# Two streams of four PSUM banks become four streams of two, with half-array matmuls, transposed values and elementwise work on GpSimd

## The chip, the core and the metric

The kernel runs on one core of one Trainium2 chip. Such a core has TensorE (matmul), VectorE, ScalarE, GpSimd and SyncE (which only issues transfers), an on-chip memory of 128 partitions (SBUF), and eight banks of 512 float32 per partition (PSUM) into which matmuls write. Each engine runs its own instructions in the order in which the program wrote them, and engines wait for one another on semaphores. The metric is the device time of one execution in microseconds (us).

## The reference

For 16 batches of 256 tokens by 128 features, in float32:

```python
x = x + layernorm(attn(layernorm(x)))        # 8 heads of 64, one shared k and v head
x = x + layernorm(ffn(layernorm(x)))         # DEPTH = 2 layers of the following

# attn: q and k l2-normalised, softmax over all 256 keys
sim = einsum('bhid,bjd->bhij', q, k); out = einsum('bhij,bjd->bhid', softmax(sim), v)
return layer_norm(out @ Wout, out_norm_g)

# one layer
h = shift_token(x)                           # second 64 features come from the token before
q, k, v = split(h @ wqkv, 3)                 # 8 heads of 64 each
q, k = rotary_xpos(l2norm(q) * qs, l2norm(k) * ksc)
o = local_attention(q, k, v)                 # key j of query i: i - 64 <= j <= i
x = x + o @ wo
h = shift_token(x); h = (h - mean) / sqrt(var + 1e-5) * ln_g + ln_b
a, g = split(h @ w1 + b1, 2)
x = x + (a * gelu(g)) @ w2 + b2
```

## The kernel before

A batch is two tiles `t` of 128 tokens. Two batches are worked on at once (`STREAMS = 2`, `s` is the stream, `k` the round, eight rounds), each with its own buffers and with four of the eight PSUM banks (`ps[s]`, called `B4`). Each engine's part of a batch is a generator that yields between steps: `attention_block` (the global attention), then for each layer `l` `layer_attention` and `layer_ffn`, then `last_norm`. A string of digits per engine in `TURNS`, read by `run_streams` and `interleave`, says whose step comes next; the second stream runs a part of a batch behind the first. That string is the whole order; nothing is decided at run time except how long a wait lasts.

Every matmul here with float32 inputs is two passes through the array, each a weight load and a stream of columns, so the profile counts two of each; a transpose (also run on TensorE, against `ident`) and a bf16 matmul are one pass.

In `layer_attention` TensorE projects `shT` (the shifted, transposed input) with `wqkv_s` to q, k and v (`project`, line 894), VectorE forms the rotary products (lines 665 and 666), sums them (`rotary_sum`, line 677) and applies the inverse norms `rn` (`normed_qk`, line 647), which GpSimd raises to the power -0.5 (line 355). q and k are transposed (line 809) and copied to SBUF by ScalarE. `kT` has all 128 partitions for each head: the head's 64 rows hold k and the other 64 hold zeros, so a score matmul contracts over 128 rows of which 64 are zero. Scores are made for a unit of two heads and one tile (`scores`, lines 926 and 930): a bf16 matmul adds the mask, then one matmul per head, over 128 keys in tile 0 and 192 in tile 1. VectorE takes the negated maximum (line 700), ScalarE the exponential with its sum (line 480), TensorE transposes the probabilities (`turn`, line 947), VectorE (line 729) and ScalarE (line 468) copy them in turn, and `values` (line 960) holds the 128x128 transposed probabilities as weights and streams 64 columns of v past them. `normed_out` (line 706) divides by the sums, `turn_out` transposes the result and `out_projection` multiplies by `wo`.

In `attention_block` a head's scores are four passes of 256 columns (line 860) and its values eight passes (line 873), with the scores of the next head made while a head's exponentials run. In `layer_ffn` two shift matrices on TensorE (lines 1003 and 1005) make the token shift.

## Time and profile before

| | us |
|---|---|
| median of three runs | 1478.1 (1477.15 to 1478.28) |
| the profiled execution | 1480.0 |
| its span, first to last instruction | 1478.2 |
| TensorE matmul, busy | 1321.5 |
| VectorE, busy | 973.4 |
| ScalarE, busy | 801.5 |
| GpSimd, busy | 367.2 |

The granted clock of TensorE was 0.981 of full speed on average. Busy times of TensorE are those of pipelined instructions: a matmul's recorded duration includes the time that its last columns take to leave the array, in which the next one is already running, so consecutive starts, not durations, tell its pace. The span in 40 slices shows TensorE at 0.8 to 0.9 or more in every slice but the first and the one but last, so there is no stage in which another engine takes its place for long.

### The profile page before, as it was taken

To read this page: it belongs to the slowest core of one execution; us is meant where nothing else is said; L and a number is where in the kernel's file an instruction comes from. 1 tells how busy PE (TensorE), PEld (TensorE's weight loads), DVE (VectorE), ACT (ScalarE), POOL (GpSimd) and SP (SyncE) were. 2 spreads that over 40 slices of the span, in tenths; PEclk is the share of its full clock that TensorE was granted. 3 is DMA by queue.
4 is the path that set the end of the run, shared out by engine and by line. 5 is a ranking of instruction groups with operands and counts; after the bars stand their busy time and mean duration, and the time that the engine had idled before them with its cause. 6 is when DMAs were issued, how large, how long until landed. Compare 5 with 4: busy or idle time off the path is not lost.

```text
span 1478.2 us, 23248 instructions
## 1 busy us (share of the span) xinstructions
PE 1321.5 (89%) x8600; PEld 1098.3 (74%) x8600; DVE 973.4 (66%) x2524; ACT 801.5 (54%) x2146; POOL 367.2 (25%) x213
## 2 busy tenths in 40 slices
PE   3989989899898998989989998999989999898987
PEld 2877778777777777877867777777778677687776
DVE  2387755876567665677656776577765777558774
ACT  1456644566446663566545665446644566445662
POOL 3133212322122222222222222222312223113320
PEclk9999999999999999999999999999999999999998
DMA  4000000000000000000000000000000000000000
GB/s 133 4 5 1 1 5 8 4 1 1 8 5 4 1 1 8 4 5 1 1 8 5 5 1 5 4 8 1 1 4 8 5 1 1 4 5 1 1 1 8
DMA packets 15330, 10.35 MB, mean 7 GB/s; under 512 B 3397, under 2 KB 14321, under 8 KB 15217
## 3 DMA queue, kind: packets, MB, share of 16 engines
q1 hardware_dynamic: 15217, 8.86, 2.1%
q8 instruction: 69, 1.13, 0.3%
q14 instruction: 44, 0.36, 0.1%
HBM read 6.76 MB, written 2.10 MB: 6 GB/s over the span
## 4 chain that ended last, share of the span: by engine, by line
PE 51%; DVE 28%; POOL 7%; ACT 7%; issue 6%; SPq 1%; DVEq 0%; POOLq 0%; ACTq 0%
PE ps L860 7%; PE ps L873 6%; PE ps L894 6%; PE ps L930 5%; DVE t L665 5%; PE ps L1016 5%; DVE t L666 4%; POOL rn L355 4%; PE ps L809 4%; DVE qk L647 4%; PE ps L960 3%; PE ps L826 3%; DVE ss L670 3%; PE ps L947 2%; PE ps L1026 2%
## 5 line engine op out<-in xcount | busy, mean ns | idle before, releaser
L355 POOL TENSOR_TENSOR rn<-ss,halfpow 128x16 f32<-128x16 f32 x64 | 236.4, 3694 | 561.5 <-DVE ss L672 561.5
L480 ACT ACTIVATE pb<-ps,nmax 128x192 f32<-128x192 f32 (+1 forms) x512 | 196.9, 392 | 145.3 <-DVE nmax L700 127.6
L960 PE MATMUL ps<-v,pT 128*128 128x64 f32 x1536 | 200.9, 267 | 0.0
L960 PEld LDWEIGHTS ps<-v,pT 128*128 128x128 f32 x1536 | 196.3, 192 | 1.0
L894 PE MATMUL ps<-wqkv_s,shT 128*128 128x512 f32 x384 | 179.7, 604 | 3.9 <-ACT shT L434 3.7
L930 PE MATMUL ps<-kT,qT 128*128 128x192 f32 (+1 forms) x1024 | 181.4, 302 | 0.0
L335 POOL TENSOR_TENSOR rstd<-arg,halfpow 128x2 f32<-128x2 f32 x96 | 66.9, 697 | 458.9 <-DVE arg L557 354.0
L700 DVE TENSOR_REDUCE nmax<-ps 128x2 f32<-128x256 f32 (+1 forms) x256 | 123.7, 487 | 52.5 <-PE ps L930 46.2
L930 PEld LDWEIGHTS ps<-kT,qT 128*128 128x128 f32 x1024 | 155.5, 192 | 3.2
L947 PE MATMUL ps<-ident,pb 128*128 128x128 f32 x768 | 130.0, 278 | 9.6 <-DVE pT L729 3.7
L860 PE MATMUL ps<-qT,kT 128*128 128x256 f32 x512 | 133.2, 386 | 5.1 <-ACT kT L417 5.1
L873 PEld LDWEIGHTS ps<-v,pb 128*128 128x128 f32 x1024 | 131.9, 193 | 6.5 <-ACT pb L425 1.8
L873 PE MATMUL ps<-v,pb 128*128 128x128 f32 x1024 | 135.0, 278 | 0.0
L425 ACT ACTIVATE pb<-ps 128x512 f32<-128x512 f32 x128 | 76.6, 599 | 99.4 <-PE ps L860 99.3
L947 PEld LDWEIGHTS ps<-ident,pb 128*128 128x128 f32 x768 | 89.2, 144 | 51.0 <-issue 41.2
L809 PE MATMUL ps<-ident,qk 128*128 128x128 f32 x640 | 93.8, 281 | 29.8 <-DVE qk L647 16.3
L665 DVE TENSOR_TENSOR t<-ps,tab 128x512 f32<-128x512 f32 x128 | 87.6, 684 | 46.6 <-ACT sq L440 46.6
L894 PEld LDWEIGHTS ps<-wqkv_s,shT 128*128 128x128 f32 x384 | 67.9, 190 | 67.7 <-issue 61.2
L860 PEld LDWEIGHTS ps<-qT,kT 128*128 128x128 f32 x512 | 91.4, 194 | 25.9 <-issue 11.5
L926 PE MATMUL ps<-maskb,identb 128*128 128x256 bf16 (+1 forms) x256 | 77.5, 303 | 36.8 <-ACT kT L456 36.8
L729 DVE COPY pT<-ps 128x512 f32<-128x512 f32 (+1 forms) x128 | 71.0, 555 | 56.5 <-PE ps L947 56.5
L440 ACT ACTIVATE sq<-ps 128x512 f32<-128x512 f32 x128 | 69.5, 595 | 71.3 <-PE ps L894 71.3
(106 smaller groups left out, 2290.1 us busy)
## 6 DMA issues: line engine op xcount, KB each, us to landing
xin<-in_L_attn_x_dram SPq DMA_DIRECT2D x16, 128.0 KB, 2.1
out_dram<-fin SPq DMA_DIRECT2D x16, 128.0 KB, 1.8
wqkv_s<-in_L_ffn_wqkv_dram SPq DMA_DIRECT2D x1, 1536.0 KB
sq<-in_L_ffn_w_dram SPq DMA_DIRECT2D x1, 682.0 KB
wo_s<-in_L_ffn_wo_dram SPq DMA_DIRECT2D x1, 512.0 KB
sq<-in_mask_dram SPq DMA_DIRECT2D x1, 256.0 KB
rot<-in_rot_dram SPq DMA_DIRECT2D x1, 256.0 KB
wq_s<-in_L_attn_Wq_dram SPq DMA_DIRECT2D x1, 256.0 KB
```

The source lines that it names most:

```text
L355: pool.tensor_tensor(rn[s][:, t, :], ss[s][:, t, :], halfpow[:, 0:2 * HEADS], ALU.pow).then_inc(rn_ready[s], 1)
L480: ins = act.activation(pb[s][2 * t + u % 2][:, e, keys(t)], B4[:, u % 2, :].rearrange("p (e n) -> p e n", e=2)[:, e, keys(t)], ACT.Exp, bi ...
L665: dve.tensor_tensor(dst[0], half, cs, ALU.mult)
L700: dve.tensor_reduce(nmax[s][:, u, :], sc, AX_X, ALU.max, negate=True).then_inc(mx_ready[s], 1)
L809: ins = pe.transpose(dst[:, c * P:(c + 1) * P], src[:, c * P:(c + 1) * P], ident[:, :])
L860: ins = pe.matmul(B4[:, hd % 2, kb * TOK:(kb + 1) * TOK], kT[s][:, hd % 2, 0, kb * P:(kb + 1) * P], qT[s][:, hd // 2, :], start=True, stop ...
L873: ins = pe.matmul(B4[:, 2 + t, cols], pb[s][hd % 2][:, kb, t * P:(t + 1) * P], v1[s][:, kb, :], start=(kb == 0), stop=(kb == TILES - 1))
L894: return pe.matmul(B4[:, bank, :], shT[s][:, t * P:(t + 1) * P], wqkv_s[l][:, part * INNER:(part + 1) * INNER], start=True, stop=True)
L926: pe.matmul(sc[:, :, kk], identb[:, :], maskb[:, t, kk].unsqueeze(1).broadcast_to([P, 2, kk.stop - kk.start]), start=True, stop=False)
L930: ins = pe.matmul(sc[:, e, kk], qT[s][:, hd // 2, t * P:(t + 1) * P], kT[s][:, hd % 2, hd // 2, kk], start=False, stop=(e == 1))
L947: ins = pe.transpose(B4[:, 2, (e * nb + b) * P:(e * nb + b + 1) * P], pb[s][2 * t + u % 2][:, e, b * P:(b + 1) * P], ident[:, :])
L960: ins = pe.matmul(B4[:, 3, hd * DH:(hd + 1) * DH], pT[s][u % 2][:, e, b, :], v8[s][:, b, hd * DH:(hd + 1) * DH], start=(b == 0), stop=(b = ...
```

## The change

The kernel is rewritten around four streams (four rounds) of two banks each (`BK`). What each engine computes for a batch changes as follows.

- `kT` holds k without the zeros. A layer's score matmuls contract over the 64 rows of one head, so the two heads of a pair use the two row halves of the array and write to different banks `e`. Tile 0 gives 8 matmuls of 128 columns, tile 1 gives 16 with 64 queries as weights and 128 keys as columns, in the two column halves. The global attention's scores use row halves in the same way. The mask is added by one bf16 matmul of 512 columns per bank.
- In a layer the values hold v (128 keys by 64 columns) as weights and stream the transposed probabilities, so the output comes out transposed and `turn_out` goes from the layers. Tile 1 needs v of keys 64 to 191 as one block (`vm`), which SyncE copies within SBUF by two transfers.
- The token shift of the feed-forward part is two transfers within SBUF (`hs`), not matmuls.
- The rotary sum and the division of the probabilities by their sums are done by GpSimd, the latter before the transposes.
- Global values stream 65 columns, not 128, past the same weights. A pair of heads goes through scores, exponentials, values and division before the next pair starts.
- Squares of q and k are one ScalarE instruction of 1024 columns; k is copied whole. Buffers share memory (`ta`, `tb`, `tc`).
- SyncE has an order string too. All five are new.

```diff
-STREAMS = 2
+STREAMS = 4
...
-        kT = per_stream(lambda s: sb(f"kT{s}", [P, 2, PAIRS, TOK]))
...
-        ps = per_stream(lambda s: ctx.enter_context(nc.psum_tensor(f"ps{s}", [P, 4, 512], F32)))
+        kT = per_stream(lambda s: sb(f"kT{s}", [P, PAIRS, TOK]))
...
+        v8 = [b[:, 0, :].rearrange("p (t n) -> p t n", t=TILES) for b in tb]
+        vm = [b[:, 1, 0:INNER] for b in tb]
...
+        ps = per_stream(lambda s: ctx.enter_context(nc.psum_tensor(f"ps{s}", [P, 2, 512], F32)))
...
+                    yield
+                    sp.wait_ge(kv_sb[s], kv_sb.at(k, 1 + l * TILES + 1))
+                    sp.wait_ge(qk_rot[s], qk_rot.at(k, l * TILES + 1))
+                    for e in range(2):
+                        sp.dma_start(vm[s][half(e), :], v8[s][half(1 - e), e, :]).then_inc(s_dma[s], 16)
+                def layer_ffn(l):
+                    yield
+                    sp.wait_ge(h_ready[s], h_ready.at(k, 1 + 2 * l))
+                    sp.dma_start(hs[s][1:P, :, :], h[s][0:P - 1, :, 64:128]).then_inc(s_dma[s], 16)
+                    sp.dma_start(hs[s][0:1, 1, :], h[s][P - 1:P, 0, 64:128]).then_inc(s_dma[s], 16)
...
+                        pool.wait_ge(qk_t[s], qk_t.at(k, j))
+                        pool.tensor_tensor(t1[s][:, t, :], t1[s][:, t, :], t2[s][:, t, :],
+                                           ALU.add).then_inc(qk_rot[s], 1)
...
+                    for t in range(TILES):
+                        for e in range(2):
+                            yield
+                            pool.wait_ge(rs_ready[s], rs_ready.at(k, 2 * (l * TILES + t) + e))
+                            probs = pb[s][:, t, e, :, :]
+                            pool.tensor_tensor(probs, probs,
+                                               rsm[s][:, t, e, :].unsqueeze(2).broadcast_to([P, PAIRS, P]),
+                                               ALU.mult).then_inc(pn_ready[s], 1)
...
+                        act.activation(sq[s][:, 0:2 * INNER].rearrange("p (a n) -> p a n", a=2), BK[:, :, :],
+                                       square).then_inc(sq_ready[s], 1)
...
-                            ins = act.activation(kT[s][rows(e), e, :, t * P:(t + 1) * P], k_ps[rows(e)], copy)
-                        ins.then_inc(qkT_sb[s], 1)
...
+                                ins = act.activation(pb[s][:, t, e, c, :], BK[:, e, cols(c)], ACT.Exp,
+                                                     bias=nmax[s][:, t, e, c:c + 1],
+                                                     accum_out=psm[s][:, t, e, c:c + 1])
...
+                        act.activation(pT[s][:, 0, :, :], BK[:, t, :].rearrange("p (c n) -> p c n", c=PAIRS),
+                                       copy).then_inc(pT_act[s], 1)
...
+                        link(dve.reciprocal(sums, head[:, :, :, DH]))
+                        dve.tensor_tensor(
+                            o[s][:, :, cols(c)].rearrange("p t (e d) -> p t e d", e=2), head[:, :, :, 0:DH],
+                            sums.unsqueeze(3).broadcast_to([P, TILES, 2, DH]), ALU.mult).then_inc(ao_sb[s], 1)
...
+                        dve.tensor_tensor(t1[s][:, t, :].rearrange("p (a h d) -> p a h d", a=2, d=DH), halves, cs,
+                                          ALU.mult)
+                        for part in range(2):
+                            turned = BK[:, part, :].rearrange("p (h b d) -> p h b d", b=2, d=DH // 2)[:, :, ::-1, :]
+                            sn = (tab[l][:, t, part, 1, :].rearrange("p (b d) -> p b d", b=2)
+                                  .unsqueeze(1).broadcast_to([P, HEADS, 2, DH // 2]))
+                            ins = dve.tensor_tensor(
+                                t2[s][:, t, part * INNER:(part + 1) * INNER]
+                                .rearrange("p (h b d) -> p h b d", b=2, d=DH // 2), turned, sn, ALU.mult)
+                        ins.then_inc(qk_t[s], 1)
...
-                    def rotary_sum(t):
-                        dve.wait_ge(qk_t[s], qk_t.at(k, l * TILES + t))
-                        dve.tensor_tensor(t1[s][:, t, :], t1[s][:, t, :], t2[s][:, t, :],
-                                          ALU.add).then_inc(qk_rot[s], 1)
...
-                        dve.tensor_tensor(
-                            o[s][:, t, :].rearrange("p (h d) -> p h d", d=DH),
-                            B4[:, 3, :].rearrange("p (h d) -> p h d", d=DH),
-                            rsm[s][:, t, :].unsqueeze(2).broadcast_to([P, HEADS, DH]),
-                            ALU.mult).then_inc(o_sb[s], 1)
...
+                        dve.reciprocal(rsm[s][:, t, e, :], psm[s][:, t, e, :]).then_inc(rs_ready[s], 1)
...
+                        dve.tensor_copy(pT[s][:, 1, :, :],
+                                        BK[:, 1 - t, :].rearrange("p (c n) -> p c n", c=PAIRS)).then_inc(pT_dve[s], 1)
...
-                        for kb in range(TILES):
-                            ins = pe.matmul(B4[:, hd % 2, kb * TOK:(kb + 1) * TOK],
-                                            kT[s][:, hd % 2, 0, kb * P:(kb + 1) * P], qT[s][:, hd // 2, :],
-                                            start=True, stop=True)
-                        ins.then_inc(as_ps[s], 1)
...
-                                ins = pe.matmul(B4[:, 2 + t, cols], pb[s][hd % 2][:, kb, t * P:(t + 1) * P],
-                                                v1[s][:, kb, :], start=(kb == 0), stop=(kb == TILES - 1))
...
+                        else:
+                            pe.wait_ge(ao_sb[s], ao_sb.at(k, c - 1))
+                        for b in range(TILES):
+                            for e in range(2):
+                                ins = pe.matmul(BK[:, e, b * TOK:(b + 1) * TOK], kT[s][half(e), 0, cols(b)],
+                                                qT[s][half(e), c, :], start=True, stop=True)
+                                if b:
+                                    ins.then_inc(s_ps[s], 1)
+                        for e in range(2):
+                            yield
+                            pe.wait_ge(p_sb[s], p_sb.at(k, 2 * c + e))
+                            for t in range(TILES):
+                                to = (2 * t + e) * P
+                                for b in range(TILES):
+                                    ins = pe.matmul(BK[:, 0, to:to + DH + 1],
+                                                    pa[s][:, c % 2, e, b, cols(t)],
+                                                    vone[s][:, b, :], start=(b == 0), stop=(b == TILES - 1))
...
-                        pe.matmul(sc[:, :, kk], identb[:, :],
-                                  maskb[:, t, kk].unsqueeze(1).broadcast_to([P, 2, kk.stop - kk.start]),
-                                  start=True, stop=False)
-                        for e, hd in enumerate(heads):
-                            ins = pe.matmul(sc[:, e, kk], qT[s][:, hd // 2, t * P:(t + 1) * P],
-                                            kT[s][:, hd % 2, hd // 2, kk], start=False, stop=(e == 1))
-                        ins.then_inc(s_ps[s], 1)
...
+                    def masked(t):
+                        pe.wait_ge(qkT_sb[s], qkT_sb.at(k, turned_at(l, t, 1)))
+                        for e in range(2):
+                            pe.matmul(BK[:, e, :].rearrange("p (c n) -> p c n", c=PAIRS), identb[:, :],
+                                      maskb[:, t, :].unsqueeze(1).broadcast_to([P, PAIRS, P]),
+                                      start=True, stop=False)
...
+                    masked(0)
+                    for c in range(PAIRS):
...
+                            ins = pe.matmul(BK[:, e, cols(c)], qT[s][half(e), c, 0:P], kT[s][half(e), c, 0:P],
+                                            start=False, stop=(c == PAIRS - 1))
...
+                    for c in range(PAIRS):
+                        for w in range(2):
+                            for e in range(2):
+                                q0, k0 = P + w * WINDOW, WINDOW + w * WINDOW
+                                ins = pe.matmul(BK[half(w), e, cols(c)], qT[s][half(e), c, q0:q0 + WINDOW],
+                                                kT[s][half(e), c, k0:k0 + P],
+                                                start=False, stop=(c == PAIRS - 1))
...
-                        for e, hd in enumerate(heads):
-                            for b in blocks(t):
-                                ins = pe.matmul(B4[:, 3, hd * DH:(hd + 1) * DH], pT[s][u % 2][:, e, b, :],
-                                                v8[s][:, b, hd * DH:(hd + 1) * DH],
-                                                start=(b == 0), stop=(b == t))
...
+                    def turned_probs(t):
+                        j = l * TILES + t
+                        for e in range(2):
+                            if t == 0:
+                                pe.wait_ge(p_sb[s], p_sb.at(k, score_at(l, t + 1, e)))
+                            elif e:
+                                pe.wait_ge(oT_sb[s], oT_sb.at(k, TILES + j - 1))
+                            pe.wait_ge(pn_ready[s], pn_ready.at(k, 2 * j + e))
+                            bank = (e + t) % 2
+                            for c in range(PAIRS):
+                                ins = pe.transpose(BK[:, bank, cols(c)], pb[s][:, t, e, c, :], ident[:, :])
+                            ins.then_inc(pT_ps[s], 1)
...
+                    for c in range(PAIRS):
+                        for e in range(2):
+                            ins = pe.matmul(BK[half(e), 0, cols(c)], v8[s][:, 0, head_cols(c, e)],
+                                            pT[s][:, e, c, :], start=True, stop=True)
...
+                    pe.wait_ge(s_dma[s], 64 * (k * DEPTH + l) + 32)
+                    for c in range(PAIRS):
+                        for w, v in enumerate((vm[s], v8[s][:, 1, :])):
+                            for e in range(2):
+                                ins = pe.matmul(BK[half(e), 1, c * P + w * WINDOW:c * P + (w + 1) * WINDOW],
+                                                v[:, head_cols(c, e)], pT[s][:, e, c, half(w)],
+                                                start=True, stop=True)
...
-                        dst = B4[:, 3, t * 64:(t + 1) * 64]
-                        ins = pe.matmul(dst, shift[:, 0, :], h[s][:, t, 64:128], start=True, stop=(t == 0))
-                        if t:
-                            ins = pe.matmul(dst, shift[:, 1, :], h[s][:, t - 1, 64:128], start=False, stop=True)
...
+def steps_of(rounds, s, parts):
+    for k in range(rounds):
+        attention_block, layer_attention, layer_ffn, last_norm = parts(s, k)
+        yield from attention_block()
+        for l in range(DEPTH):
+            yield from layer_attention(l)
+            yield from layer_ffn(l)
+        yield from last_norm()
```

TensorE, in the middle of the program, one layer of one stream (`ps1`) from tile 1's scores to its values. Before:

```order
L926 MATMUL ps1<-maskb,identb 128x2x192
L930 MATMUL ps1<-kT1,qT1 128x192 x2
L960 MATMUL ps1<-v8_1,pT1_0 128x64 x4
L1016 MATMUL ps0<-actT0,w1_s 128x256 x4
L1016 MATMUL ps0<-actT0,w1_s 85x256 x2
L947 MATMUL ps1<-ident,pb1_2 128x128 x4
L960 MATMUL ps1<-v8_1,pT1_1 128x64 x4
L947 MATMUL ps1<-ident,pb1_3 128x128 x4
L960 MATMUL ps1<-v8_1,pT1_0 128x64 x4
```

Each unit of two heads has its mask, scores, transposes and values as separate rows, in four banks; work of the other stream (`ps0`) stands between them.

After, the same part of one stream (`ps3`) from tile 1's mask to tile 0's values:

```order
L853 MATMUL ps3<-maskb,identb 128x512 x2
L890 MATMUL ps3<-kT3,qT3 64x128 x16
L776 MATMUL ps2<-wo_s,qT2 128x128 x4
L966 MATMUL ps1<-w2_s,kT1 128x128 x2
L966 MATMUL ps1<-w2_s,hid2_1 128x128
L836 MATMUL ps0<-wqkv_s,xT0 128x512 x2
L906 MATMUL ps3<-ident,ta3 128x128 x4
L966 MATMUL ps1<-w2_s,kT1 128x128 x2
L966 MATMUL ps1<-w2_s,hid2_1 128x128
L906 MATMUL ps3<-ident,ta3 128x128 x4
L923 MATMUL ps3<-tc3,tb3 64x128 x8
```

A unit of two heads was scored, turned and multiplied, with the next unit behind it in its own banks; now all eight heads of a tile are scored in 16 instructions, and what stands between a stream's steps is work of three other streams.

GpSimd, in the middle of the program. Before:

```order
L335 TENSOR_TENSOR rstd0<-arg0,halfpow 128x2 x2
L355 TENSOR_TENSOR rn0<-ss0,halfpow 128x16 x2
L335 TENSOR_TENSOR rstd1<-arg1,halfpow 128x2 x2
L355 TENSOR_TENSOR rn1<-ss1,halfpow 128x16 x2
L335 TENSOR_TENSOR rstd0<-arg0,halfpow 128x2
L355 TENSOR_TENSOR rn0<-ss0,halfpow 128x16 x2
L335 TENSOR_TENSOR rstd1<-arg1,halfpow 128x2
L355 TENSOR_TENSOR rn1<-ss1,halfpow 128x16 x2
```

Only powers stand there, in turns of two or so per stream; none of them is left out or reshaped by the change.

After, GpSimd at the corresponding place, with the sums and multiplications (`ta`) of streams 1 to 3:

```order
L359 TENSOR_TENSOR ta2<-ta2,rsm2 128x512 x2
L348 TENSOR_TENSOR ta3<-ta3,tb3 128x1024
L359 TENSOR_TENSOR ta1<-ta1,rsm1 128x512
L352 TENSOR_TENSOR rn3<-ss3,halfpow 128x16
L359 TENSOR_TENSOR ta2<-ta2,rsm2 128x512
L328 TENSOR_TENSOR rstd1<-arg1,halfpow 128x2
L359 TENSOR_TENSOR ta2<-ta2,rsm2 128x512
L328 TENSOR_TENSOR rstd0<-arg0,halfpow 128x2
L359 TENSOR_TENSOR ta3<-ta3,rsm3 128x512 x4
L328 TENSOR_TENSOR rstd0<-arg0,halfpow 128x2
```

Between the powers there now stand sums of 1024 columns and multiplications of 512, and a power of one stream stands behind the multiplications of another.

## Rows read from the trace of the kernel before

**Rows 1.** Page, span and busy time of each engine, share of the span, instructions

```profile
span 1478.2 us, 23248 instructions
...
PE 1321.5 (89%) x8600; PEld 1098.3 (74%) x8600; DVE 973.4 (66%) x2524; ACT 801.5 (54%) x2146; POOL 367.2 (25%) x213
```

**Rows 2.** Busy time by stretch: us; PE, PEld, DVE, ACT, POOL, (x) instructions; clock; DMA

```profile
0.00:30.00 30.00, 9.53 (x34) 6.95 (x34) 6.47 (x37) 3.54 (x7) 7.38 (x22) 1.00 0.57 164
...
300.00:600.00 300.00, 273.85 (x1803) 228.78 (x1804) 196.16 (x508) 169.06 (x447) 72.33 (x39) 0.99 0.01 4
```

**Rows 3.** Instructions in order of time, TensorE, 699.8 to 707 us: start, us, what

```profile
699.80 3.65 PE L894 MATMUL ps<-wqkv_s,shT 128*128 128x512 f32 x8
703.28 0.60 PE L947 MATMUL ps<-ident,pb 128*128 128x128 f32 x4
703.72 0.33 PE L926 MATMUL ps<-maskb,identb 128*128 128x384 bf16 x1
703.88 0.81 PE L930 MATMUL ps<-kT,qT 128*128 128x192 f32 x4
704.53 1.00 PE L960 MATMUL ps<-v,pT 128*128 128x64 f32 x8
705.37 1.94 PE L894 MATMUL ps<-wqkv_s,shT 128*128 128x512 f32 x4
```

**Rows 4.** Chain that ended last, in order of time, 601 to 604 us: start, us

```profile
601.41 0.87 PE ps L860 x4
602.27 0.89 PE ps L873 x8
603.16 0.87 PE ps L860 x4
```

**Rows 5.** Groups by line and shape, TensorE: xcount | busy us, mean ns | idle before

```profile
L960 PE MATMUL ps<-v,pT 128*128 128x64 f32 x1536 | 200.9, 267 | 0.0
...
L947 PE MATMUL ps<-ident,pb 128*128 128x128 f32 x768 | 130.0, 278 | 9.6 <-DVE pT L729 3.7 <-ACT pb L480 1.5
```

**Rows 6.** Groups by line and shape, VectorE

```profile
L665 DVE TENSOR_TENSOR t<-ps,tab 128x512 f32<-128x512 f32 x128 | 87.6, 684 | 46.6 <-ACT sq L440 46.6
...
L677 DVE TENSOR_TENSOR t<-t 128x1024 f32<-128x1024 f32 x64 | 77.9, 1218 | 0.0
...
L700 DVE TENSOR_REDUCE nmax<-ps 128x2 f32<-128x384 f32 x128 | 69.9, 551 | 44.4 <-PE ps L930 44.4
...
L706 DVE TENSOR_TENSOR o<-ps,rsm 128x512 f32<-128x512 f32 x64 | 44.3, 692 | 2.2
L729 DVE COPY pT<-ps 128x512 f32<-128x512 f32 x64 | 44.0, 687 | 47.5 <-PE ps L947 47.5
```

**Rows 7.** Groups by line and shape, ScalarE

```profile
L456 ACT ACTIVATE kT<-ps 64x512 f32<-64x512 f32 x128 | 75.2, 588 | 4.9 <-PE ps L809 4.1
...
L468 ACT ACTIVATE pT<-ps 128x512 f32<-128x512 f32 x64 | 38.4, 600 | 24.1 <-PE ps L947 24.1
...
L499 ACT ACT_TABLE_LOAD x24 | 30.8, 1283 | 0.4
```

**Rows 8.** Groups by line and shape, GpSimd

```profile
L355 POOL TENSOR_TENSOR rn<-ss,halfpow 128x16 f32<-128x16 f32 x64 | 236.4, 3694 | 561.5 <-DVE ss L672 561.5
...
L324 POOL MEMSET kT<- 128x2048 f32 x2 | 3.6, 1812 | 0.0
```

**Rows 9.** Instructions in order of time, GpSimd, 613 and 642 us

```profile
613.50 3.81 POOL L355 TENSOR_TENSOR rn<-ss,halfpow 128x16 f32<-128x16 f32 x1 [8.61 <-DVE ss L672]
...
642.34 2.90 POOL L355 TENSOR_TENSOR rn<-ss,halfpow 128x16 f32<-128x16 f32 x1 [8.61 <-DVE ss L672]
```

**Rows 10.** Instructions in order of time, VectorE, the same two places

```profile
613.33 1.22 DVE L677 TENSOR_TENSOR t<-t 128x1024 f32<-128x1024 f32 x1
...
642.64 1.22 DVE L677 TENSOR_TENSOR t<-t 128x1024 f32<-128x1024 f32 x1
```

**Rows 11.** Page, DMA issues: xcount, KB each, us from issue to landing

```profile
xin<-in_L_attn_x_dram SPq DMA_DIRECT2D x16, 128.0 KB, 2.1
```

881 lines of the change are left out of this document (389 added, 492 removed).

## The prediction

> **What bounds the kernel now.** I read the page first, for who is busy: TensorE 1321.5 of 1478.2 us, VectorE 973.4, ScalarE 801.5, GpSimd 367.2 [rows 1]. The stretches come second, to see whether one stage differs: from 300 to 600 us TensorE is busy 273.85 of 300 us, as it is everywhere except at the start, where it works 9.53 of the first 30 us while the weights arrive [rows 2]. So there is one long steady part, and TensorE bounds it. Its recorded durations overlap, so the third view is its instructions in order of time, where starts give the pace. Eight passes of 512 columns take from 699.80 to 703.28, 0.435 us each; four transposes 0.44 us, 0.110 each; a bf16 mask of 384 columns 0.16; four passes of 192 columns 0.65, 0.163 each; eight value passes of only 64 columns 0.84, 0.105 each [rows 3]. In the chain four passes of 256 columns take 0.86 and eight of 128 take 0.89, so 0.215 and 0.111 [rows 4]. The reader is to see that 64 columns are no cheaper than 128: below 128 the pace is that of loading 128 weight columns, about 0.108 us.
>
> Now I count all 8600 passes [rows 1] by shape, from the loops of the code: 448 of 512 columns (195 us), 896 of 256 (194), 512 of 192 (83), the 256 bf16 masks at 0.16 and about 0.12 (36), and some 6460 of 128 or fewer (698). That is 1206 us, 0.816 of the span. The rest, 272 us, is the start, the end, and waits of TensorE for a stream's next operand.
>
> **TensorE, what goes, stays and comes.** Gone are the transposes of the layers' output (8 per batch and layer), a third of the transposes of probabilities (24 become 16, of the 768 in [rows 5]), and the shift matmuls. Of the 1536 passes of the values [rows 5] and the 1024 of the layer scores none stays as it is. Unchanged are the 448 passes of 512 columns (195), 384 of 256 in the feed-forward part (83), and 3712 transposes and passes at 0.108 (401), the global values among them: they go from 128 streamed columns to 65, which gains nothing by the reading above. The masks become 128 of 512 bf16 columns, 27 us at the 0.215 of 256 float32 columns, which matches 384 columns in 0.16. The fixed part is 706 us.
>
> The new part is half-array work: global scores 512 passes of 256 columns; layer scores 512 passes (tile 0) and 1024 with 64 weight columns (tile 1); values 512 with 64 weight columns (tile 0) and 1024 with 64 weights and 64 columns (tile 1). No row of before has a half array, so I bound it. **Upper end**: nothing overlaps and nothing is shorter; 512 x 0.217 + 3072 x 0.108 = 443 us. **Lower end**: passes in different halves run at the same time, and half the weight columns load in half the time; 55 + 28 + 28 + 28 + 14 = 153 us. **Between them**: columns of different halves overlap, but weights are loaded one after another, at 0.108 per 128 columns and 0.054 per 64: 55 + 55 + 55 + 28 + 55 = 249 us. I take the middle, because [rows 3] show the weight load as what sets the pace of every narrow pass, and nothing shows two loads at once. It can't be below nothing, since the passes must at least be issued.
>
> There are 192 groups of half-array work (four per batch and layer, four per batch in the global attention), so 384 changes between the whole array and halves. If the array must empty at a change, that exposes what a lone pass has beyond its pace, 278 - 108 ns = 0.17 us [rows 5], so 0 to 65 us; I take 30. TensorE's work is then 706 + 249 + 30 = 985 us, between 859 and 1214 at the ends (1206 before).
>
> The Trainium skill (TensorEngine Tiling, key properties) says that tiles load and multiply in parallel and that changing the mode drains the array. By its first half the sum would be 859 + 30 = 889, which is a rival below; by its second half the 30 would go towards 65.
>
> **VectorE.** The rotary sum goes: -78; it is 64 x 1218 ns [rows 6]. The maxima become 128 instructions of 512 columns in place of 256, 87 at the 684 ns of line 665 for 124 before (-37). The division of the output in the layers goes (-44, [rows 6], and -13 for its reciprocals), 128 small reciprocals come (+22). Copies of probabilities: 64 of 512 columns stay and 64 of 256 go (-27). Rotary products save the fixed part of 64 instructions (-10). Sum: 973 - 187 = 787 us.
>
> **ScalarE.** k is copied in 64 instructions, not 128 halves (-37 of 75.2), the smaller copies of probabilities go (-24), squares are 1024 columns at a time and two small copies trade (-6); the exponentials of 512 heads and tiles remain. Function tables are loaded 64 times in the order of the changed program, 48 before, at 1283 ns (+20) [rows 7]. Sum: 801 - 47 = about 755 us.
>
> **GpSimd.** 64 sums of 1024 columns and 128 multiplications of 512 come. GpSimd shows no such operation. Its fill of 2048 columns takes 1812 ns, 0.9 ns per column and one stream of data; its power takes 3694 ns for 16 columns, up to 230 ns per column [rows 8]. A sum is arithmetic of the fill's kind, not a power, so I take three streams of data, two read and one written: 2.7 ns per column, 2.7 and 1.35 us, 346 us in all. The low end is the fill's pace (0.9 and 0.45 us, 115 us); the high end, the power's, is 30 ms and rules itself out only by what it would mean. The Trainium skill (GPSIMD Engine Reference, performance versus the Vector engine) has 4497 ns for a sum of 2048 columns; by it the two would be 2.25 and 1.12 us and the sum 287 us.
>
> A power that starts 0.17 us behind VectorE's sum of two SBUF operands takes 3.81 us, and one that starts ahead of it takes 2.90, while the sum takes 1.22 either way [rows 9, 10]. So the two engines exclude each other for reads of this kind. Of the 64 powers nearly all are the long kind (mean 3694). With the sum gone the powers lose some 50 us: 367 - 50 + 346 = 663 us. The exclusion now turns round: a VectorE instruction with two SBUF operands (64 of 1.22 us, and about 80 small ones) can wait for a GpSimd sum. With GpSimd in new work 0.3 of the time and 1 us left on average, this is some 40 us on VectorE, for which it has room at 787 of 1200. The Trainium skill (SBUF — State Buffer, on the shared port pair) states such an exclusive lock, and adds VectorE's copies and scalar operations in fast modes to it; the trace agrees on the first. By its addition the cost to VectorE would be about 100 us, not 40, and still hidden.
>
> **Transfers.** The load of `x` lands after 2.1 us [rows 11]. The two copies of v start when v is in SBUF and are needed after both tiles' exponentials, over 10 us later: hidden. The shifted half is on the stream's path: 2.1 us in place of six passes (0.65), 1.5 us x 32 layers of all batches / 4 streams = 12 us if nothing covered it; three other streams do. Behind SyncE's waits stand transfers of other streams, x and output among them, needed late.
>
> **Sum.** All engines shrink alike: TensorE to 0.82 of before, VectorE 0.81, ScalarE 0.94; only GpSimd grows, to 0.55 of the new span. If TensorE fills 0.816 of the span as now, 985 / 0.816 = 1207 us. Two forces on that fill oppose each other: a stream has two banks, so that its matmuls, the copy of their result and the next matmuls stand in series; and there are four streams to fill the gap. I let them cancel, with a little for the second: 1200 us of span. The profiled execution is 1480.0 against a median of 1478.1, the difference doesn't matter here, and I forecast 1200 us, with 1130 to 1280 for a fill of 0.87 to 0.77.
>
> **Rivals.** (A) Halves overlap fully, weight loads too: 889 / 0.816 = 1090 us (1020 at a fill of 0.87). For it: the work is laid out in alternating halves. Against: no row shows it, and VectorE would be at 0.72 and begin to bound. (B) The change doesn't do what it says: float32 passes in halves don't overlap. 706 + 443 + 30 = 1179, over 0.816 is 1445 us, and 1355 at 0.87. For it: [rows 3], where less work in a pass brought no shorter pass. (C) The streams' chains bind. The whole work of a batch on all four engines is (985 + 787 + 755 + 663) / 16 = 199 us; with no other stream in the way four rounds take 800 us plus 26 for the start. At 1200 a batch may last 293 us, 94 of them behind other streams' work. A chain has some 185 steps between engines, so that is 0.5 us a step. If a step waits 0.75 us, the time is 26 + 4 x 338 = 1380. **Slower than before** it is from 363 us a batch on, that is 0.89 us a step, a fill of 985 / 1478 = 0.67. The place is `layer_attention`, where maxima, exponentials, reciprocal, GpSimd's multiplication and the transposes of one tile follow one another with both banks held; a power or sum of another stream standing ahead on GpSimd costs 2.7 to 2.9 us at a time. With 1 us a step it would be 26 + 4 x 384 = 1560.
>
> **Chances.** Forecast 0.45, A 0.20, B 0.15, C faster than before 0.12, C slower 0.08. The range for 8 in 10 goes from inside A to inside B and C, 1050 to 1410. A measurement of this kernel tells 0.2% from no change. Faster by more 0.90, within 0.2% 0.02 (B and C meet the old time in passing), slower 0.08.
>
> **What would show it.** The starts of the passes of one score group in tile 1: 32 passes in 1.7 us is the middle, 0.9 full overlap, 3.5 none. Busy VectorE near 787, ScalarE 755, GpSimd 663 (a sum 2.7 us, a multiplication 1.35). Wrong it is if TensorE idles in pieces of a microsecond waiting for GpSimd or ScalarE while no engine is above 0.75 (C), or if GpSimd's new operations are above 5 us each, since then it is itself the longest.

## The result, and the profile after

The changed kernel takes 1533.6 us (median of 4 runs, 1531.5 to 1534.8) beside 1478.1 us for the kernel before, a ratio of 1.0376 with a 95% interval of 1.0358 to 1.0394. It is slower by 3.8%; 1200 us was forecast.

The page of the changed kernel, busy times and then two of its rows of 40 slices, answers to [rows 1]:

```profile
span 1533.0 us, 21932 instructions
...
PE 1124.3 (73%) x8280; PEld 847.5 (55%) x8280; DVE 858.5 (56%) x2204; ACT 716.0 (47%) x1970; POOL 619.6 (40%) x412
...
PE   4996676657899575756799856765869976774765
...
PEclk9997788878899888788899877877879987896987
```

TensorE has less to do, as forecast: 1124 us busy, 197 fewer than before. But it is idle for 409 us of the span, before 157. No other engine is above 56%. The last row is new: the granted clock is under 0.9 of full in 29 of the 40 slices, 0.854 in the mean, where the kernel before had 0.981. The stretches answer to [rows 2]; in 300 to 600 us TensorE is busy 231 us where it was 274:

```profile
300.00:600.00 300.00, 231.23 (x1758) 175.14 (x1758) 179.50 (x474) 148.55 (x410) 126.06 (x80) 0.88 0.05 11
...
900.00:1200.00 300.00, 221.30 (x1616) 171.38 (x1612) 150.86 (x396) 140.25 (x379) 108.65 (x72) 0.81 0.04 9
```

What TensorE waited for (who waits, for whom: us in total, times, longest us), and under it the largest wait of VectorE:

```profile
PE ps L906 <- POOL ta L359: 105.6, 19, 10.6
PE ps L923 <- DVE tc L689: 101.6, 25, 7.4
PE ps L933 <- issue: 65.6, 22, 7.9
PE ps L761 <- DVE y L549: 30.5, 10, 7.5
```

```profile
DVE st L536 <- DMA hs<-h: 103.8, 30, 5.7
```

Three waits make up 273 of TensorE's 409 idle us. They are few and long, up to 10.6 us, and all lie in one place of `layer_attention`: the transposes of the probabilities behind GpSimd's multiplication (L906), the values behind the copy of those transposes (L923), and tile 1's values (L933), which come after them. ("Issue" stands where the profile names no releaser; in the place below, L933 starts 0.10 us after the copy at L689 ends.) VectorE stands 30 times, once for almost every layer of a batch, for the shifted half of `h`.

One such place, in order of time (start, us, engine, line; in brackets the idle time before it and who ended it):

```profile
718.91 1.82 PE L923 MATMUL ps<-tc,tb 128*64 128x128 f32 x16 [2.97 <-DVE tc L689]
...
721.57 0.63 PE L761 MATMUL ps<-ident,y 128*128 128x128 f32 x2
...
723.84 0.18 DVE L662 RECIPROCAL rsm<-psm 128x4 f32<-128x4 f32 x1 [4.19 <-ACT ta L461]
...
724.10 2.05 POOL L359 TENSOR_TENSOR ta<-ta,rsm 128x512 f32<-128x512 f32 x2 [3.67 <-DVE rsm L662]
...
726.29 1.09 PE L906 MATMUL ps<-ident,ta 128*128 128x128 f32 x4 [4.08 <-POOL ta L359]
727.42 0.69 DVE L689 COPY tc<-ps 128x512 f32<-128x512 f32 x1 [2.19 <-PE ps L906]
...
728.21 1.98 PE L933 MATMUL ps<-tc,tb 128*64 128x64 f32 x32 [0.83 <-issue]
...
730.12 3.31 PE L776 MATMUL ps<-wo_s,qT 128*128 128x128 f32 x16
...
733.48 1.89 PE L953 MATMUL ps<-xT,w_s 128*128 128x256 f32 x8
...
733.91 0.72 SPq L296 DMA_DIRECT2D hs<-h  x1
734.67 2.82 SPq L297 DMA_DIRECT2D hs<-h  x1
...
739.66 0.23 DVE L536 BATCH_NORM_STATS2 st<-h 128x6 f32<-128x64 f32 x1 [3.30 <-DMA hs<-h]
```

The next turn in TensorE's string after 722.2 us belongs to a stream whose multiplication isn't done. Behind it in the string stands L953 of another stream, a feed-forward part, whose operand was ready by 724.1: ScalarE copied it then, the one L484 of this stretch.

```profile
723.68 0.41 ACT L484 ACTIVATE xT<-ps 128x256 f32<-128x256 f32 x1
```

It runs only at 733.48. VectorE, ScalarE and GpSimd are busy 5.6, 4.9 and 5.4 us of the 17 us from 716 to 733, so the work that TensorE doesn't do isn't done elsewhere: all four stand idle for most of the stretch. The stretches from 700 to 716 and from 716 to 733 us, read as [rows 2]:

```profile
700.00:716.00 16.00, 11.73 (x98) 7.65 (x96) 10.88 (x32) 9.10 (x26) 10.86 (x8) 1.00 0.03 6
716.00:733.00 17.00, 9.17 (x72) 8.01 (x73) 5.62 (x17) 4.86 (x20) 5.42 (x4) 0.70 0.00 0
```

The granted clock, the third number from the end, is 1.00 in the first, where TensorE was kept busier, and 0.70 in the second, so part of that one ran at 1.2 GHz. What comes after the idle pieces is slow: sixteen passes of L776 take 3.31 us here and 2.05 at 762.61, L933 1.98 and 1.15 at 761.53. So these idle pieces are paid twice, as waits and as slower passes behind them.

Last, groups by line that answer to [rows 6, 8], the new GpSimd work and VectorE beside it:

```profile
L352 POOL TENSOR_TENSOR rn<-ss,halfpow 128x16 f32<-128x16 f32 x64 | 194.6, 3041 | 10.5 <-DVE ss L643 8.4
L348 POOL TENSOR_TENSOR ta<-ta,tb 128x1024 f32<-128x1024 f32 x64 | 153.3, 2396 | 197.1 <-DVE tb L636 197.1
L359 POOL TENSOR_TENSOR ta<-ta,rsm 128x512 f32<-128x512 f32 x128 | 143.6, 1130 | 156.8 <-DVE rsm L662 156.5
L650 DVE TENSOR_TENSOR ta<-ta,rn 128x1024 f32<-128x1024 f32 x64 | 84.6, 1323 | 0.0
...
L643 DVE TENSOR_SCALAR ss<-ss 128x16 f32<-128x16 f32 x64 | 48.4, 756 | 2.2
```

In the kernel before, the same operation as the last of these stood in line 672:

```profile
L672 DVE TENSOR_SCALAR ss<-ss 128x16 f32<-128x16 f32 x64 | 11.2, 175 | 2.2
```

### The profile page after: what moved, and what is told of

Its sections match the earlier page's. It is cut to its first block, busy times and chain, and to the rows that moved or that the text cites. A ratio compares the mean times of both kernels' runs of the same rounds, so it can differ in the third digit from the quotient of the medians.

```text
span 1533.0 us, 21932 instructions
## 1 busy us (share of the span) xinstructions
PE 1124.3 (73%) x8280; PEld 847.5 (55%) x8280; DVE 858.5 (56%) x2204; ACT 716.0 (47%) x1970; POOL 619.6 (40%) x412
## 3 DMA queue, kind: packets, MB, share of 16 engines
q8 instruction: 66, 1.08, 0.3%
## 4 chain that ended last, share of the span: by engine, by line
PE 43%; DVE 23%; DMA 9%; issue 8%; ACT 8%; POOL 5%; SPq 3%; POOLq 0%; DVEq 0%; ACTq 0%
DMA hs<-h 9%; PE ps L836 7%; PE ps L824 5%; PE ps L761 5%; PE ps L776 4%; ACT ta L461 4%; PE ps L953 4%; PE ps L933 3%; PE ps L923 3%; PE ps L814 3%; PE ps L906 3%; DVE tb L636 3%; DVE ta L630 3%; DVE y L549 2%; DVE st L536 2%
## 5 line engine op out<-in xcount | busy, mean ns | idle before, releaser
L348 POOL TENSOR_TENSOR ta<-ta,tb 128x1024 f32<-128x1024 f32 x64 | 153.3, 2396 | 197.1 <-DVE tb L636 197.1
L836 PE MATMUL ps<-wqkv_s,xT 128*128 128x512 f32 x384 | 212.8, 686 | 9.5 <-DVE tb L636 5.8
L461 ACT ACTIVATE ta<-ps,nmax 128x128 f32<-128x128 f32 x512 | 180.8, 381 | 73.3 <-DVE nmax L657 72.8
L359 POOL TENSOR_TENSOR ta<-ta,rsm 128x512 f32<-128x512 f32 x128 | 143.6, 1130 | 156.8 <-DVE rsm L662 156.5
L352 POOL TENSOR_TENSOR rn<-ss,halfpow 128x16 f32<-128x16 f32 x64 | 194.6, 3041 | 10.5 <-DVE ss L643 8.4
L906 PE MATMUL ps<-ident,ta 128*128 128x128 f32 x512 | 93.9, 321 | 117.2 <-POOL ta L359 105.6
L906 PEld LDWEIGHTS ps<-ident,ta 128*128 128x128 f32 x512 | 71.5, 166 | 143.3 <-issue 122.1
L824 PEld LDWEIGHTS ps<-vone,ta 128*128 128x128 f32 x1024 | 125.5, 196 | 14.5 <-issue 7.6
L824 PE MATMUL ps<-vone,ta 128*128 128x65 f32 x1024 | 128.7, 277 | 1.6 <-ACT ta L419 1.5
L923 PE MATMUL ps<-tc,tb 128*64 128x128 f32 x512 | 54.2, 378 | 101.6 <-DVE tc L689 101.6
L761 PE MATMUL ps<-ident,ta 128*128 128x128 f32 x672 | 109.9, 304 | 24.6 <-DVE ta L650 16.3
L953 PE MATMUL ps<-xT,w_s 128*128 128x256 f32 (+1 forms) x384 | 112.4, 430 | 4.1 <-DVE kT L713 3.1
L761 PEld LDWEIGHTS ps<-ident,ta 128*128 128x128 f32 x672 | 87.3, 158 | 49.2 <-DVE ta L650 25.0
L461 ACT ACTIVATION_READ_ACCUMULATOR ta<-ps,nmax 128x1 f32 x512 | 112.9, 221 | 0.0
L933 PE MATMUL ps<-tc,tb 128*64 128x64 f32 x1024 | 56.4, 293 | 69.3 <-issue 65.6
L923 PEld LDWEIGHTS ps<-tc,tb 128*64 128x64 f32 x512 | 43.6, 195 | 111.5 <-issue 110.2
```

Source lines behind the costliest of these rows:

```text
L348: pool.tensor_tensor(t1[s][:, t, :], t1[s][:, t, :], t2[s][:, t, :], ALU.add).then_inc(qk_rot[s], 1)
L352: pool.tensor_tensor(rn[s][:, t, :], ss[s][:, t, :], halfpow[:, 0:2 * HEADS], ALU.pow).then_inc(rn_ready[s], 1)
L359: pool.tensor_tensor(probs, probs, rsm[s][:, t, e, :].unsqueeze(2).broadcast_to([P, PAIRS, P]), ALU.mult).then_inc(pn_ready[s], 1)
L461: ins = act.activation(pb[s][:, t, e, c, :], BK[:, e, cols(c)], ACT.Exp, bias=nmax[s][:, t, e, c:c + 1], accum_out=psm[s][:, t, e, c:c + 1])
L761: ins = pe.transpose(dst[:, cols(c)], src[:, cols(c)], ident[:, :])
L824: ins = pe.matmul(BK[:, 0, to:to + DH + 1], pa[s][:, c % 2, e, b, cols(t)], vone[s][:, b, :], start=(b == 0), stop=(b == TILES - 1))
```

## The experiments

Two theories. **Order**: the instructions are cheaper, as forecast, but the written turns don't fit the new waits. Each engine takes the streams in the order of a fixed string (`TURNS`), and a turn whose operands are late holds all four streams. **Chains and instructions**: each stream's own chain has grown by the transfer, the multiplication and the port conflicts, and these cost in any order.

The first three runs keep the changed kernel's turns and take one suspect away each; the second adds to TensorE's string one step per layer, for the matmuls of the shift.

**No shift transfer.** The second half of `h` is used unshifted; both transfers and the wait go.

```diff
-                    sp.wait_ge(h_ready[s], h_ready.at(k, 1 + 2 * l))
-                    sp.dma_start(hs[s][1:P, :, :], h[s][0:P - 1, :, 64:128]).then_inc(s_dma[s], 16)
-                    sp.dma_start(hs[s][0:1, 1, :], h[s][P - 1:P, 0, 64:128]).then_inc(s_dma[s], 16)
...
-                    dve.wait_ge(s_dma[s], 64 * (k * DEPTH + l + 1))
...
```

> The changed kernel without the two transfers of the shifted half and the wait for them: the feed-forward part takes the second half of h unshifted, so the token shift is left out there. All else and every order string stay. Theory T (the time is lost because TensorE waits for long chains in a fixed order, and the shift transfer, 5.6 us from the residual to the statistics in the trace of the changed kernel, is the longest single step of a chain): 32 of these, shared by four streams, are 45 us of each stream's chain; the time falls by 60 to 140 us, to 1395 to 1475 us. Rival R1 (the transfer is covered by the three other streams, as the prediction had it): within 15 us of 1534. The mean granted clock, 0.854, rises under T.

Measured 1422.3 us (1421.8 to 1424.2), 111 less, at clock 0.883.

**The shift by three matmuls**, complete in what it computes:

```diff
+                    yield
+                    pe.wait_ge(h_ready[s], h_ready.at(k, 1 + 2 * l))
+                    for t in range(TILES):
+                        dst = BK[:, 0, t * 64:(t + 1) * 64]
+                        ins = pe.matmul(dst, shift[:, 0, :], h[s][:, t, 64:128], start=True, stop=(t == 0))
+                        if t:
+                            ins = pe.matmul(dst, shift[:, 1, :], h[s][:, t - 1, 64:128], start=False, stop=True)
+                    ins.then_inc(s_dma[s], 1)
...
```

> The changed kernel with the token shift of the feed-forward part by three matmuls against the shift matrices into the free bank 0, as in the kernel before; one more step per layer in TensorE's order string, put where the residual is ready; nothing is left out. Theory T: within 20 us of the run without the shift, 1400 to 1490 us, since the six passes cost 0.7 us where the transfer took 5.6. Rival R1: 1534 to 1560 us (only the added passes, 32 x 0.7 = 22 us, are seen).

Measured 1425.7 us (1425.1 to 1426.1), 108 less. So under these turns what costs is the arrival by transfer, 3.4 us per layer of a batch (108 / 32), and not the shift.

**No multiplication on GpSimd**; the transposes wait for the exponentials instead.

```diff
-                            pool.wait_ge(rs_ready[s], rs_ready.at(k, 2 * (l * TILES + t) + e))
-                            probs = pb[s][:, t, e, :, :]
-                            pool.tensor_tensor(probs, probs,
-                                               rsm[s][:, t, e, :].unsqueeze(2).broadcast_to([P, PAIRS, P]),
-                                               ALU.mult).then_inc(pn_ready[s], 1)
...
-                            pe.wait_ge(pn_ready[s], pn_ready.at(k, 2 * j + e))
+                            pe.wait_ge(p_sb[s], p_sb.at(k, score_at(l, t, e)))
```

> The changed kernel without GpSimd's 128 multiplications of probabilities by inverse sums, and without the wait for them: the division by the softmax sums of the layers is left out. The sums' reciprocals stay. Theory T: the waits of TensorE for line 359 (105.6 us in the trace) are a chain step of about 1.1 to 4 us before each tile's transposes; the time falls by 60 to 120 us, to 1415 to 1475, and VectorE's busy time falls by some 20 us because it no longer waits for the shared port behind a multiplication. Rival R2 (GpSimd's waits only show where something later would stop TensorE anyway): less than 25 us gained.

Measured 1445.8 us (1445.0 to 1447.3), 88 less. The wait of L906 for L359 is gone, but L933's grew (the lines of this kernel stand five lower, so these are L933 and L923):

```profile
PE ps L928 <- issue: 105.5, 24, 9.0
PE ps L918 <- DVE tc L684: 101.4, 25, 7.5
```

Both suspects are real, but each could be a link of the chains as well as a turn that comes too early. The next run separates the two: the changed kernel with nothing but the five strings replaced. The new ones were written for the durations that the trace of the changed kernel shows. Of TensorE's string, the first line:

```diff
     "tensor": (
-        "0001312120320301020011012013201302101220102120020110130112312112033032330312102003023223100330121131"
+        "2202030123132021002322020033220200220202202030033030033221311331110302131312013121330121122200011133"
...
```

> Every instruction, wait and transfer of the changed kernel is kept; only the five strings that name whose turn it is on each engine are other ones, written for the durations that the trace of the changed kernel shows (one-row transfer landing after about 5.7 us, GpSimd sum 2.40 us, multiply 1.13 us, overlapped half-array matmuls 0.03 to 0.06 us each). Theory 'order': the 1534 us are made of turns at which an engine stands behind one stream's unfinished work while other streams have work ready (L906 behind the multiply 106 us, L923 behind tc 102 us, DVE L536 behind hs 104 us). Then this run is far below the changed kernel, 1150 to 1260 us, the waits of TensorE shrink to a third, and the granted clock goes back above 0.95. Rival 'chains': the added latencies bind in any order, since each stream's own chain of 363 us and more per batch has got longer; then it stays within 5% of 1534 us (above 1450). Rival 'instructions': the changed instructions are dearer than the ones before, VectorE's 859 us busy and TensorE's 1124 us stay, and the time is 1400 or more.

Measured 1245.2 us (1242.9 to 1245.4), ratio to before 0.841 [0.838, 0.844]: 288 us less with every instruction kept. Its page, and then its wait of VectorE for the shifted half:

```profile
PE 1037.4 (83%) x8280; PEld 763.7 (61%) x8280; DVE 870.0 (70%) x2204; ACT 727.5 (59%) x1976; POOL 641.0 (52%) x412
...
PEclk9999999999998999899898999899998988999888
```

```profile
DVE st L536 <- DMA hs<-h: 6.9, 9, 1.7
```

VectorE is even a little busier than in the changed kernel (870 us, 859). The rival of dearer instructions (1400 us or more) and that of the chains (above 1450) both fall. Which of the five strings brings how much wasn't tried. The transfer is now covered: 6.9 us of waits in place of 103.8.

**Shift by matmuls with turns of its own.**

> The token shift by three matmuls (as in the second run, 1426 us) together with turns written for its own durations, complete in what it computes. Theory 'order': 1130 to 1240 us, 1 to 2% below the run with the transfers and new turns, because a covered transfer costs nearly nothing while an uncovered one cost 108 us. If the shift transfer is a cost of its own in any order, the gap to that run is as large as between the first two kernels, some 7%. Rival 'chains' or 'instructions': above 1380 us.

Measured 1251.4 us (1243.7 to 1252.2). That is above the 1130 to 1240 us that I gave. The intervals of this ratio (0.841 to 0.849) and of the last meet: I had expected 1 to 2% less than the run with the transfers, and there was none. The two ways to shift, each with turns of its own, cost the same here, where they were 108 us apart.

**Row halves undone**, under the changed kernel's turns: the scores of both heads of a pair read the same 64 rows. The diff shows L890; L814 and L879 change likewise.

```diff
-                                ins = pe.matmul(BK[half(w), e, cols(c)], qT[s][half(e), c, q0:q0 + WINDOW],
-                                                kT[s][half(e), c, k0:k0 + P],
+                                ins = pe.matmul(BK[half(w), e, cols(c)], qT[s][half(0), c, q0:q0 + WINDOW],
+                                                kT[s][half(0), c, k0:k0 + P],
```

> The operand halves of the scores (L814, the sandwich's, and L890 with them) all read the rows of the first head of a pair, so that the two heads of a pair lie in the same 64 rows of the array and only the column halves can go side by side; the scores are those of the wrong head, and all else, the turns too, is the changed kernel's. Theory 'order': L890 goes from 0.03 to about 0.06 us each, 1536 x 0.03 = 46 us more busy TensorE in its bursts, L873-like bursts of the sandwich's scores double too; with the turns fixed each burst's extra microsecond lies on the path as often as TensorE does (43%), so 20 to 60 us more: 1550 to 1590. Rival: matmuls in two row halves already don't overlap, then nothing changes (1534 within 5).

Measured 1597.2 us (1596.9 to 1600.0), 64 more, just above what I had allowed. TensorE's busy time grew by 111 us (1235.3), so under these turns TensorE's own time counts for little more than half.

**No copies of v.** `vm` isn't written and `v8`'s own half is read in its place.

> The copies of v's halves to the other partitions (L291) are left out, with the wait of TensorE for them; the sandwich's values are then partly those of the wrong half. Theory 'order': these 2 transfers per layer land long before their readers and cost only the queue's time ahead of the shift's issue, so 1534 less 0 to 15 us. Rival 'transfers queue up': SyncE's turns hold the shift's transfers behind the copies' waits (L289 stood 251 us), and without them the shift starts earlier: 1480 or less.

Measured 1529.2 us (1528.6 to 1529.6), 4 less, with an interval of the ratio to before (1.029 to 1.038) that meets the changed kernel's. These transfers were hidden, as forecast.

**Other turns again.** The last runs ask how far turns alone can go. The same instructions with a third set of strings:

```diff
     "tensor": (
-        "0001312120320301020011012013201302101220102120020110130112312112033032330312102003023223100330121131"
+        "0003123103001203200331103003301300330100310100331221312310310321320213210220010121120032032020231213"
...
```

> The changed kernel's instructions with yet another set of turns, in which the streams are laid so that no engine waits more than about a microsecond for one stream. Theory 'order': the first new set (1245 us, ratio to the kernel before 0.841) was not the floor; with TensorE busy for some 1000 us at the full clock, this one gives 1150 to 1215 us, and TensorE is busy for 85% of it or more. Rival 'chains': 1245 was the floor that the streams' own latencies set; then 1235 to 1260.

Measured 1188.9 us (1185.4 to 1192.2), ratio 0.804 [0.802, 0.806]. This is the fastest complete version, 19.6% faster than the kernel before (whose own string was left as it was: what other turns would give there wasn't tried). Its page and what TensorE waited for:

```profile
PE 1023.8 (86%) x8280; PEld 758.2 (64%) x8280; DVE 862.1 (73%) x2204; ACT 738.0 (62%) x1986; POOL 633.7 (53%) x412
...
PEclk9999899899999899899999998999899999998899
```

```profile
PE ps L906 <- ACT ta L461: 19.3, 20, 3.0
PE ps L836 <- DVE tb L636: 16.7, 11, 3.9
PE ps L761 <- DVE ta L650: 16.7, 15, 2.5
```

No wait for another engine is above 20 us in total, and L906's wait for L359 and L923's for L689 are nearly gone (0.4 and 2.5 us in all). The waits aren't fewer but shorter: 150 of 0.96 us in the mean, where the changed kernel has 162 of 2.4 us.

**The same with the shift by matmuls:**

> The same with the token shift by three matmuls per layer and turns of its own. Theory 'order': a transfer that other streams cover costs nothing, so within 25 us of the run with the transfers: 1140 to 1215. If instead the one-row transfer's 5.7 us is a cost in any order (32 x 5.7 = 182 us, or the 108 us that it cost in the changed kernel), this run is 100 us or more faster than that one.

Measured 1195.3 us (1194.0 to 1197.1), 6 more than with the transfers.

**The same turns, row halves undone:**

> The last set of turns but one with the scores' row halves undone (as in e4_rows_undone, the scores are of the wrong head). Theory 'order': the same extra TensorE time, now on an engine that is busy for 85%, costs at least what it did under the changed kernel's turns (63 us) and not more than the extra busy time itself: 50 to 90 us over the run with these turns and both halves, 1215 to 1290. If the halves only paid because of the bad turns, under 20 us.

Measured 1285.3 us (1283.9 to 1289.0), 96 more, which is within the times I gave and above the 50 to 90 us of difference. Groups by line, first with both halves in use and then with the rows undone:

```profile
L814 PE MATMUL ps<-qT,kT 64*128 64x256 f32 x512 | 72.4, 407 | 0.7 <-ACT kT L413 0.7
...
L879 PE MATMUL ps<-kT,qT 64*128 64x128 f32 x512 | 37.4, 286 | 0.0
...
L890 PE MATMUL ps<-kT,qT 64*64 64x128 f32 x1024 | 35.5, 276 | 0.0
```

```profile
L814 PE MATMUL ps<-qT,kT 64*128 64x256 f32 x512 | 125.9, 388 | 0.7 <-ACT kT L413 0.7
...
L879 PE MATMUL ps<-kT,qT 64*128 64x128 f32 x512 | 70.7, 292 | 0.0
L890 PE MATMUL ps<-kT,qT 64*64 64x128 f32 x1024 | 66.6, 279 | 0.0
```

The mean of one pass stays the same, and the busy time nearly doubles: 118 us in these three lines. With turns that fit, 84% of TensorE's extra busy time (96 of 115 us) is in the end time; with those of the changed kernel it was 57% (64 of 111). So a microsecond saved on TensorE was worth more under the turns that fit.

**The same turns, no multiplication:**

> The same turns with the GpSimd multiply by 1 over the sum left out (the layers' outputs are not divided by it; VectorE's reciprocals stay). Under the changed kernel's turns this took 88 us away. Theory 'order': GpSimd is a follower with slack once TensorE need not stand behind it, so 0 to 30 us less than the run with these turns and the multiply. Rival: each multiply is a link of 1.1 us in every stream's chain and its port use slows VectorE, and both cost in any order; then 60 us or more less.

Measured 1189.6 us (1185.2 to 1190.6), the same as with it. The 144 us of GpSimd work that took 88 us of the changed kernel's time costs nothing here.

**Neither transfer nor multiplication, under the changed kernel's turns:**

> The changed kernel's own turns, with the shift's transfers (as in e1_no_shift_transfer) and the GpSimd multiply (as in e3_no_gpsimd_multiply) both left out; the shift and the division by the sum are missing from what it computes. Alone they took 111 and 88 us away. Theory 'order': the two hold up different turns of the same order, at different places in a batch, so both gains come together or better, since with shorter stalls the clock also stays up more of the time: 1534 - 111 - 88 = 1335, 1290 to 1345. If both removed the same stalls (the streams' chains merely have slack once one is gone), it is 1390 or more. In neither case does it come down to the 1189 us that other turns reach with both operations kept.

Measured 1317.1 us (1315.1 to 1319.1), 217 less than the changed kernel, where the two alone give 111 + 88 = 199. They hold up different turns, and the clock gains with both (0.919, alone 0.883 and 0.879). Even without both operations it is 128 us slower than the best turns with both. TensorE's waits at L933 and L923 remain there (nine lines lower in this kernel):

```profile
PE ps L924 <- issue: 93.9, 24, 7.9
PE ps L914 <- DVE tc L681: 83.3, 26, 8.5
```

**What follows.** Of the 346 us of span between the changed kernel and the fastest one, 245 are idle time of TensorE (1533.0 - 1124.3 = 409, 1187.4 - 1023.8 = 164), and 100 are longer busy time of the same 8280 passes (1124.3 against 1023.8), at a mean granted clock of 0.854 against 0.965. No run sets the clock apart from the turns, but with about as many waits in both kernels little else is seen that could make the passes longer. Both parts come from the turns, the only thing that differs between the two programs.

## Why the prediction was wrong

**The step that failed** is the one on the fill: "Two forces on that fill oppose each other ... I let them cancel". It rested on "there are four streams to fill the gap", as the sentence on the shift did, "three other streams do". Four streams fill a gap only if the string lets one of them in. I kept the fill of 0.816 from the kernel before, where TensorE was busy for 89% of the span, and put it on new waits with new turns that I hadn't laid against any duration. In the changed kernel three waits at such turns took 273 us of TensorE's time, and VectorE stood 104 us for the shifted half. By the prediction's own TensorE sum the fill came out at 985 / 1533 = 0.64, below the 0.67 that rival C gave as the point from which the change is slower. Rival C's place was right too: `layer_attention`, between multiplication, transposes and values. So was its price: 1533 us are 377 us a batch, (377 - 199) / 185 = 0.96 us a step. But C put the waiting down to the chains, with other streams' powers and sums standing ahead. The runs show that the chains alone don't set it: with the same instructions in each, other strings give 1245 and 1189 us.

The clock was no step of the prediction at all. The fill of before held a clock of 0.981 within it; at 0.854 the passes took up to 100 us more than in the fastest version.

**TensorE's work** was mis-sized the other way. I took the middle, 249 us for the half-array passes and 30 for changes of mode. The bursts (the passes of one such group, one behind the other) show the overlap of rival A. In the fastest version, where the next burst stands right behind:

```profile
443.33 1.10 PE L890 MATMUL ps<-kT,qT 64*64 64x128 f32 x32
444.36 1.09 PE L953 MATMUL ps<-xT,w_s 128*85 128x256 f32 x4
...
455.07 1.16 PE L879 MATMUL ps<-kT,qT 64*128 64x128 f32 x16
456.16 1.09 PE L923 MATMUL ps<-tc,tb 128*64 128x128 f32 x16
457.19 0.66 PE L906 MATMUL ps<-ident,ta 128*128 128x128 f32 x4
...
470.74 1.15 PE L933 MATMUL ps<-tc,tb 128*64 128x64 f32 x32 [0.26 <-issue]
471.82 1.16 PE L776 MATMUL ps<-wo_s,qT 128*128 128x128 f32 x8
```

From start to start 32 passes of L890 take 1.03 us, 16 of L879 1.09, 16 of L923 1.03 and 32 of L933 1.08. Eight of L814 take 1.06 (606.72 to 607.78 us). Over 32, 32, 32, 32 and 64 such bursts that is 33 + 35 + 33 + 35 + 68 = 204 us, changes of mode included, for the 279 forecast. The lower end was 153, but its last term is wrong by its own rule: L933 uses two column halves, not four quarters, so its 1024 passes of 64 columns are 28 us and not 14, and the lower end is 167. What the bursts take above it is 37 us, 0.19 us for each of the 192, and all five kinds show it, 0.17 to 0.23 us. The prediction allowed up to 0.17 us for each change, and a burst has two, into halves and back. So, as an estimate, the half-array passes were mis-sized (167 us for 249) and the changes nearly right (37 for 30). TensorE's work is then 706 + 204 = 910 us, not 985. What misled was [rows 3]: they show that a pass of 64 columns is no shorter than one of 128, and say nothing on two loads in different halves. The Trainium skill (TensorEngine Tiling (Array Packing), key properties) has tiles load and multiply in parallel; the bursts agree with it, in float32. Its other half, a drain at a change of mode, fits the 0.19 us a burst, but no run shows it apart.

That the fastest run ends at 1189 us, so near to 1200, is partly chance: 910 us of work at a fill of 910 / 1187 = 0.77, not 985 at 0.816.

**GpSimd**: 620 us for 663. The sum takes 2.40 us (2.7 forecast) and the multiplication 1.13 (1.35). The powers fell from 3694 to 3041 ns, 42 us where I said some 50.

**VectorE**: 859 us for 787. The term for the port was 40 us for instructions with two SBUF operands. L650 shows only 103 ns each, 7 us. But the scalar operation at L643, one operand, 16 columns, takes 756 ns where the same operation on the same 128 x 16 tile took 175 before: 37 us that I had at nothing. Its shortest is 174 ns and its longest 2245, nearly one GpSimd sum. Laid against GpSimd's instructions in the trace, the 37 that start while a sum runs take 240 to 2245 ns, the 5 that start in a multiplication 420 to 940, and the other 22 take 170 to 180. The normalisations at L549 grew in the same manner, `y<-h` of 64 columns to 439 ns from 308. Here the Trainium skill (SBUF — State Buffer, on the shared port pair) was nearer: it counts VectorE's operations in fast modes to those that exclude GpSimd, which I had put at about 100 us; the 72 us by which VectorE came out above the forecast lie below that. Whether L643 runs in such a mode no run shows. The extra is hidden once the turns fit: with VectorE busy for 870 us the second set of turns ran 288 us faster.

**ScalarE**: 716 us for 755. The loads of function tables came out as counted, 64. The busy times of its groups by line and shape add up to 51 us less than before, near the 47 forecast; the rest lies in records that overlap, which the engine's busy time counts once.

**The shift transfer** I had at 2.1 us and covered. After the sum of `h` ends at 733.88 us the data is there at 739.6, 5.7 us later: two transfers in one queue, the second issued when the first one's 0.72 us are over. The chain that ended last has a row of its own for the second:

```profile
734.67 4.90 DMA hs<-h
```

The load of `x` in [rows 11] was the wrong neighbour: it is wide, this is one row of 64 numbers from partition 127 to partition 0. "Covered" failed under the turns as written (108 us) and held under fitted ones. **The copies of v** were hidden, as said.

## What to carry to other kernels

Where each engine takes several streams in a written order, a new latency is covered only by what the order puts between its start and the turn that needs it. The runs show that for this kernel. So cost such a change by laying the new durations along the written turns, not by busy sums over the old fill, and write the turns again after each change of durations before judging its instructions. And where long idle pieces of TensorE are expected, look for a second cost beside the wait, as here: slower passes behind it.

## What the runs showed of the hardware that was not expected

- Issuing the transfer of one row of 64 float32 numbers from one partition to another holds SyncE's queue for 2.78 us in the middle (2.69 to 2.84, 32 times), while the 127 rows issued just ahead of it take 0.72. In the fastest version it is the same, 2.78 us. No run issues the one row alone.
- A VectorE instruction of 16 columns and one SBUF operand (L643) took up to 2245 ns while a GpSimd sum ran, for 174 with GpSimd idle.
- Float32 passes in all four quarters of the array (L890) go at 0.032 us each, against 0.11 for a whole-array pass of the same 128 columns. The five kinds of bursts in halves and quarters, 0.87 us each by the corrected lower end, took 0.17 to 0.23 us more.
- With turns that leave TensorE idle in 162 pieces of 2.4 us in the mean, the granted clock was 0.854; with the same instructions and pieces of 1.09 and 0.96 us it was 0.956 and 0.965.
